# Top-32 attention on one core: scores turned keys-first, and the 32 largest found by two picks and two rounds

**Trace summary.** The page is one execution under the profiler, slowest core; times in us unless marked ns, Lnnn a source line. Parts: engine busy times, 40 slices in busy tenths (PEclk is TensorE's granted clock), DMA queues, the critical chain, the costliest instruction groups (busy, mean ns, idle before and its releaser), DMA issues. The chain is left out here.

```text
span 3428.6 us, 77423 instructions
## 1 busy us (share of the span) xinstructions
PE 2727.2 (80%) x23469; PEld 1888.0 (55%) x23470; DVE 2805.7 (82%) x20098; ACT 1970.0 (57%) x3382; POOL 1826.1 (53%) x1278
## 2 busy tenths in 40 slices
PE   7838888888888888888888888832713999999990
PEld 5514445454544445454545454521603999999990
DVE  6749999999999999999999999944713766667653
ACT  2228888888888888888888888820200222222220
POOL 1017777777777777777777777710153111111107
PEclk9969999999999999999999999965856999999995
DMA  6961121121121111211211212011222112211206
GB/s 204 253 178 32 32 51 42 32 62 32 32 61 32 44 50 32 62 32 32 62 32 39 55 32 61 3 30 33 92 74 92 55 64 69 69 66 68 67 28 193
DMA packets 141983, 220.41 MB, mean 64 GB/s; under 512 B 22432, under 2 KB 103584, under 8 KB 138496
## 3 DMA queue, kind: packets, MB, share of 16 engines
q1 hardware_dynamic: 116608, 171.43, 18.3%
q0 software_dynamic: 9472, 29.37, 2.8%
q10 hardware_dynamic: 15488, 14.68, 1.3%
HBM read 142.02 MB, written 73.40 MB: 63 GB/s over the span
## 5 line engine op out<-in xcount | busy, mean ns | idle before, releaser
L568 DVE MAX8 a_cand<-a_sc 128x8 f32<-128x43 f32 (+1 forms) x12288 | 1682.8, 201 | 42.8 <-ACT a_sc L506 42.6
L640 POOL TENSOR_SCALAR a_low<-a_sc,a_top 128x1024 bf16<-128x1024 f32 x512 | 1456.2, 2844 | 0.0
L513 ACT ACTIVATE a_ex<-a_ps_e,a_nmax 128x1024 f32<-128x1024 f32 x512 | 577.7, 1128 | 149.4 <-PE a_ps_e L418 149.4
L506 ACT COPY a_sc<-a_ps_s 128x1024 f32<-128x1024 f32 x512 | 531.5, 1038 | 187.5 <-PE a_ps_s L406 170.7
L520 ACT COPY a_exT<-a_ps_t 128x512 f32<-128x512 f32 x1024 | 552.5, 602 | 0.3 <-PE a_ps_t L439 0.3
L439 PEld LDWEIGHTS a_ps_t<-a_ident,a_ex 128*128 128x128 f32 x4096 | 478.2, 140 | 102.1 <-ACT a_ex L513 1.0
L439 PE MATMUL a_ps_t<-a_ident,a_ex 128*128 128x128 f32 x4096 | 529.8, 272 | 0.8 <-ACT a_exT L520 0.8
L427 PE MATMUL a_ps_c<-a_low,a_row_of 128*16 128x512 bf16 x1024 | 307.2, 382 | 255.6 <-POOL a_low L640 214.7
L416 PE MATMUL a_ps_e<-a_ks,a_qs 96*128 96x512 bf16 x1024 | 394.3, 385 | 0.0
L418 PE MATMUL a_ps_e<-a_low,a_lowest 128*128 128x512 bf16 x1024 | 390.1, 381 | 0.0
L1292 POOL TENSOR_TENSOR e_wl<-e_raw,e_wh 128x2048 fp32r<-128x2048 f32 x24 | 110.5, 4603 | 519.9 <-DVE e_wh L1429 519.9
(11 more groups left out here) (196 smaller groups left out, 4676.4 us busy)
## 6 DMA issues: line engine op xcount, KB each, us to landing
scr_v<-p_vp SPq DMA_DIRECT2D x32, 512.0 KB, 6.1
a_vs<-scr_v SPq DMA_DIRECT2D x32, 512.0 KB, 5.8
a_mask<-in_mask SPq DMA_DIRECT2D x32, 512.0 KB, 6.6
scr_k<-p_kp SPq DMA_DIRECT2D x96, 128.0 KB, 2.4
a_ks<-scr_k SPq DMA_DIRECT2D x32, 384.0 KB, 4.7
a_qs<-scr_q SPq DMA_DIRECT2D x192, 64.0 KB, 5.2
scr_disp<-a_zeros SPq DMA_DIRECT2D x32, 320.0 KB, 6.9
e_xin<-scr_disp SPq DMA_DIRECT2D x40, 256.0 KB, 2.7
```

Of the source, the lines that this page charges most:

```text
L506: nc.scalar.copy(sc[:, i % 4, :], ps_s[:]).then_inc(copied[u], 1)
L513: nc.scalar.activation(ex[:, s % 2, :], ps_e[:], ACT.Exp, bias=nmax[:, v, s:s + 1]).then_inc(expd, 1)
L568: ins = nc.vector.max(c[:, 8 + n:8 + n + 7 * CH + 1:CH], sc[:, i % 4, pl.cut[n]:pl.cut[n + 1]])
L640: nc.gpsimd.tensor_scalar(low[:, i % 2, :], sc[:, i % 4, :], top[:, u, i, pl.TOPK - 1:pl.TOPK], None, ALU.is_lt).then_inc(lowed, 1)
```

**Starting point.**

- median of 3 runs: 3430.61 us
- the profiled execution: 3430.36 us
- its span (first to last instruction): 3428.6 us
- mean granted clock: 0.931
- busy share of the span: PE 80%, DVE 82%, ACT 57%, POOL 53%

**Computes.**

```python
scores = jnp.einsum('bhqd,bhkd->bhqk', q, k) / jnp.asarray(np.sqrt(DK), (scores_dtype := q.dtype))
scores = jnp.where(mask[:, None] == 0, jnp.asarray(NEG, scores.dtype), scores)
vals, idx = jax.lax.top_k(scores, kk)
p = jax.nn.softmax(vals, axis=-1)
vg = jnp.take_along_axis(v[:, :, None, :, :], idx[..., None], axis=3)
ctx = jnp.einsum('bhqk,bhqkd->bhqd', p, vg)
```

**Modification.** Scores are made as before, two tiles ahead. Work behind the 32nd score goes by heads of four tiles instead of tiles. PE makes the scores a second time with keys as rows (`mark`: 128 keys by 512 queries, two blocks of keys a step), with three more contraction rows: -1 on the side of the keys, and the row maximum in three bf16 terms on the side of the queries (`turn_peak`, `shift`), so the maximum is subtracted in the product. It adds -2^100 where a score is under the 32nd, with pieces of that marker (`side`, now 12 buffers) as weights. The exponential (`exp`) then already lies with keys as rows, and `values` reads it at once; the transposes and their copies are gone. `turn_out` turns and sums four partial outputs in one product with a stacked identity. DVE multiplies by the reciprocal. The square of the mask is gone.

DVE's chain has other widths. First pick: the 8 largest of the 24 chunk maxima. They are replaced in place; second pick: the 8 largest of ranks 1 and 2 (48 wide). After another replace two rounds over all 80 give the remaining 16. The maximum over 120 stands beside them, and links stand at other places. Where one of the 16 picks is under the 32nd score, `find_odd` flags the tile for the repair. The masking of a head begins at step 7 behind its first tile.

Cut to its core (lines that are gone are left out where they are not needed; they stand above):

```diff
+FLOOR = 2.0 ** 100
...
+    SHIFT = 3
+    PAIRS = KB // 2
+    FIRST = 7
+    SIDES = 12
+    END = NT + 12
...
-        cand = sb("a_cand", [P, 2, TILES, NC])
+        side = sb("a_side", [P, SIDES, S2], BF16)
+        pT = sb("a_pT", [P, KB, S])
+        cand = sb("a_cand", [P, 4, NC])
...
+        def head_at(s, after):
+            h, n = divmod(s - after, QT)
+            return (h, n) if 0 <= h < NH else (None, n)
...
+            sp.wait_ge(set0, 4)
+            for I in range(pl.ITER):
+                u = I % 2
+                if I >= 2:
+                    sp.wait_ge(pv_done, 2 * HG * (I - 1))
...
+            def mark(H, n):
+                u, j = H // HG % 2, H % HG
+                if n == 0:
+                    pe.wait_ge(shifted, H + 1)
+                if H or n:
+                    pe.wait_ge(expd, PAIRS * H + n)
+                for i in range(2):
+                    k = 2 * n + i
+                    keys = slice(k * P, (k + 1) * P)
+                    nc.tensor.matmul(ps_e[:, i * S:(i + 1) * S], ks[:, u, j, keys], qs[:, u, j, :], start=True, stop=False)
+                if n == 0:
+                    pe.wait_ge(sided, QT * H + QT)
+                for i in range(2):
+                    k = 2 * n + i
+                    keys = slice(k * P, (k + 1) * P)
+                    for qt in range(QT):
+                        mm = nc.tensor.matmul(ps_e[:, i * S + qt * P:i * S + (qt + 1) * P],
+                                              side[:, (QT * H + qt) % SIDES, keys], big[:], start=False, stop=qt == QT - 1)
+                mm.then_inc(marked, 1)
...
+            def turn_peak(H):
+                pe.wait_ge(peaked, H + 1)
+                if H:
+                    pe.wait_ge(shifted, H)
+                for qt in range(QT):
+                    mm = nc.tensor.matmul(ps_r[KR:KR + SHIFT, qt * P:(qt + 1) * P], peak[:, H % 2, qt, :], identb[:],
+                                          start=True, stop=True, tile_position=(0, KR))
+                mm.then_inc(peak_turned, 1)
+            def values(H, half):
+                u, j = H // HG % 2, H % HG
+                pe.wait_ge(expd, PAIRS * H + 2 * half + 2)
+                if half == 0 and H:
+                    pe.wait_ge(out_sb, H)
+                for c in range(4):
+                    k = 4 * half + c
+                    mm = nc.tensor.matmul(ps_o[VW * c:VW * (c + 1), :], vs[:, u, k, VW * j:VW * (j + 1)], pT[:, k, :],
+                                          start=(half == 0), stop=(half == 1), tile_position=(0, VW * c))
                 mm.then_inc(pv_done, 1)
+            def turn_out(H):
+                pe.wait_ge(out_sb, H + 1)
+                if H:
+                    pe.wait_ge(normed, H)
+                for qt in range(QT):
+                    mm = nc.tensor.matmul(ps_u[:, qt * VW:(qt + 1) * VW], outT[:, H % 2, qt * P:(qt + 1) * P], stack[:],
+                                          start=True, stop=True)
+                mm.then_inc(out_turned, 1)
+            for s in range(-2, END):
+                H, n = head_at(s, FIRST)
+                if H is not None:
+                    mark(H, n)
+                if 0 <= s - 4 < NT:
+                    count(s - 4)
+                H, n = head_at(s, FIRST + 2)
+                if H is not None and n % 2 == 0:
+                    values(H, n // 2)
+                H, n = head_at(s, 5)
+                if H is not None and n == 0:
+                    turn_peak(H)
+                H, n = head_at(s, 13)
+                if H is not None and n == 0:
+                    turn_out(H)
+                if s + 2 < NT:
+                    scores(s + 2)
...
+            def copy(T):
+                act.wait_ge(scored, T + 1)
+                if T >= 4:
+                    act.wait_ge(sided, T - 3)
+                nc.scalar.copy(sc[:, T % 4, :], ps_s[:]).then_inc(copied, 1)
+            def shift(H):
+                u, j = H // HG % 2, H % HG
+                act.wait_ge(peak_turned, H + 1)
+                nc.scalar.copy(qs[KR:KR + SHIFT, u, j, :], ps_r[KR:KR + SHIFT, :]).then_inc(shifted, 1)
+            def exp(H, n):
+                act.wait_ge(marked, PAIRS * H + n + 1)
+                if H:
+                    act.wait_ge(pv_done, 2 * (H - 1) + 1 + n // 2)
+                nc.scalar.activation(pT[:, 2 * n:2 * n + 2, :].rearrange("p k q -> p (k q)"), ps_e[:], ACT.Exp
+                                     ).then_inc(expd, 1)
+            def take_out(H):
+                act.wait_ge(pv_done, 2 * H + 2)
+                if H >= 2:
+                    act.wait_ge(out_turned, H - 1)
+                nc.scalar.copy(outT[:, H % 2, :], ps_o[:]).then_inc(out_sb, 1)
+            def count_mask(I):
+                u = I % 2
+                act.wait_ge(mask_in[u], 16 * (I // 2 + 1))
+                if I:
+                    act.wait_ge(mask_seen, I)
+                nc.scalar.activation(sign[:], mask[:, u], ACT.Sign, accum_out=nonzero[:, I:I + 1]).then_inc(mask_seen, 1)
+            def sum_counts(I):
+                act.wait_ge(counted, I + 1)
+                if I:
+                    act.wait_ge(summed, I)
+                nc.scalar.activation(counts[:], ps_c[0:TILES, :], ACT.Copy, accum_out=lows[:, I:I + 1]).then_inc(summed, 1)
+            for s in range(-1, END):
+                if s + 1 < NT:
+                    copy(s + 1)
+                H, n = head_at(s, 6)
+                if H is not None and n == 0:
+                    shift(H)
+                H, n = head_at(s, FIRST)
+                if H is not None:
+                    exp(H, n)
+                H, n = head_at(s, 12)
+                if H is not None and n == 0:
+                    take_out(H)
+                I, i = divmod(s - 4, TILES)
+                if i == TILES - 1 and 0 <= I < pl.ITER:
+                    sum_counts(I)
+                I, i = divmod(s, TILES)
+                if i == 9 and I < pl.ITER:
+                    count_mask(I)
...
+            SLOTS = 8
+            def chunks(T, n0, n1):
+                c = cand[:, T % 4, :]
                 for n in range(n0, n1):
+                    ins = nc.vector.max(c[:, 8 + n:8 + n + 7 * CH + 1:CH], sc[:, T % 4, pl.cut[n]:pl.cut[n + 1]])
                 if n1 == CH:
+                    ins.then_inc(chunked, 1)
+            def pick(T, r):
+                if r == 0:
+                    dve.wait_ge(chunked, T + 1)
                 else:
+                    dve.wait_ge(culled, 3 * T + 1)
+                nc.vector.max(top[:, T // TILES % 2, T % TILES, 8 * r:8 * r + 8], cand[:, T % 4, 8:8 + (r + 1) * CH]
+                              ).then_inc(picked, 1)
+            def best_of_rest(T):
+                c = cand[:, T % 4, :]
+                nc.vector.max(c[:, 0:8], c[:, 8 + NA:NC]).then_inc(rested, 1)
+            def cull(T, r):
+                m = top[:, T // TILES % 2, T % TILES, 8 * r:8 * r + 8]
+                if r < 2:
+                    dve.wait_ge(picked, 2 * T + r + 1)
+                    c = cand[:, T % 4, 8:8 + (r + 1) * CH]
+                else:
+                    dve.wait_ge(topped, 2 * T + 1)
+                    c = cand[:, T % 4, 0:8 + NA]
+                nc.vector.match_replace(c, m, c, TAKEN).then_inc(culled, 1)
+            def round_of(T, r):
+                if r == 2:
+                    dve.wait_ge(rested, T + 1)
+                dve.wait_ge(culled, 3 * T + r)
+                nc.vector.max(top[:, T // TILES % 2, T % TILES, 8 * r:8 * r + 8], cand[:, T % 4, 0:8 + NA]).then_inc(topped, 1)
+            def invert(H):
+                dve.wait_ge(out_turned, H + 1)
+                nc.vector.reciprocal(rden[:, H % 2, :], ps_u[:, 0:QT * VW].rearrange("p (t c) -> p t c", c=VW)[:, :, DK]
+                                     ).then_inc(recip, 1)
+            def normalise(H):
+                I, j = H // HG, H % HG
+                dve.wait_ge(recip, H + 1)
+                nc.vector.tensor_tensor(attn[:, I * QT:(I + 1) * QT, j * DK:(j + 1) * DK],
+                                        ps_u[:, 0:QT * VW].rearrange("p (t c) -> p t c", c=VW)[:, :, 0:DK],
+                                        rden[:, H % 2, :].unsqueeze(2).broadcast_to([P, QT, DK]), ALU.mult
+                                        ).then_inc(normed, 1)
+            for s in range(END):
+                if s < NT:
+                    dve.wait_ge(copied, s + 1)
+                H, n = head_at(s, 14)
+                for p in range(SLOTS):
+                    if s < NT:
+                        chunks(s, CH * p // SLOTS, CH * (p + 1) // SLOTS)
+                    if H is not None and n == 0 and p == 1:
+                        invert(H)
+                    if H is not None and n == 0 and p == 4:
+                        normalise(H)
+                    T = s - 1
+                    if 0 <= T < NT:
+                        if p == 0:
+                            if T % TILES == 0 and T >= 2 * TILES:
```

(91 more changed lines are left out.)

265 lines of the change are left out of this document (72 added, 193 removed).

**Estimate beforehand.** DVE was taken as the bound, full throughout attention at 3.909 us a tile. From 3430.36 us, less 90 (chain), plus 19 (normalising), 7 (start), 4 (end) and 1 (repair), came 3371 us, range 3352 to 3408.

**Outcome.** The edit saved 1.8% of the run time.

The changed kernel takes 3369.89 us (median of 4 runs, 3367.16 to 3371.16) against 3430.94 us (4 runs) beside it: a ratio of 0.9819, 95% interval 0.9804 to 0.9833. The forecast was 3371 us, range 3352 to 3408. The profiled execution took 3371.16 us with a span of 3369.4.

What follows compares the result with a forecast made beforehand.

Steps and rivals of the forecast that it cites:

- The bound: In attention, DVE alone has no slack: busy 499.99 of 500 us, 3.909 us a tile, 2001 us of the 3428.6 us span.
- The chain's price: DVE's narrower maxima and replaces remove 176 elements a tile at 1.0 ns: 90 us saved over 512 tiles, bounds 61 to 95.
- The low slope of 0.86: DVE's price per element in ns from 43 to 80 wide, used for the low bound of 61 us saved.
- The double wait: DVE's wait for rest and cull before the third maximum, costed at nothing.
- Normalising: Its move from ACT to DVE adds one multiply a head at 0.15 us: 19 us added, 18 to 28.
- ACT, PE and POOL hidden: Per tile ACT 2.4, PE 2.6 to 3.2 and POOL 3.4 us fit under DVE's 3.77; removed ACT work returns nothing.
- Start, end, repair: POOL's fill before the first scores adds 7 us, the end of attention 4 (-2 to +10), redoing flagged tiles 1 (0 to 2).
- No tile was flagged for a pick: Rival in the repair: picks outside the 32 flag more tiles at 24 us each; two give 3419 us; chance 0.03.
- The sum: Whole kernel: 3430.36 - 90 + 19 + 7 + 4 + 1 = 3371 us; with all bounds, 3355 to 3417.
- The price by count: Rival on DVE: an instruction costs by its count, not its width, giving 3461 us; chance 0.03.
- PE's granted clock: Rival: PE with more idle time drops to the 1.2 GHz level and becomes the bound, 3988 us if throughout; chance 0.07.
- DVE's wait for score copies: Rival: POOL frees buffers late or a head's first mark holds score matmuls up; about 3400 us, 3380 to 3425; chance 0.13.

Runs made afterwards that it cites:

- the chain alone: The kernel before with only the new DVE chain and its low-pick flag; transposes, copies and normalising on ACT stay: 3344.78 us, ratio 0.9745.
- the outputs' copy moved alone: The changed kernel with masking one tile earlier (step 6 for 7) and outputs copied out one step earlier (11 for 12): 3373.8 us, ratio 0.9826.
- the repeated measurement: The changed kernel, unaltered, measured again as the base for small differences: 3370.19 us, ratio 0.9817 against the kernel before.

**Why the prediction was right.**

- **The bound.** DVE was full before, is full after, and is full in the kernel without the maximum over 120. Shown.
- **The chain's price.** Taken at 1.0 ns, 90 us; measured 1.05 ns, 0.184 x 512 = 94 us. The low slope of 0.86, from the chunk maxima to those over 80, was no fair end: after, a chunk of 43 lasts 215 ns and a pick of 48 lasts 213, so chunks lie above the line of the others ((247 - 188) / 56 = 1.05 ns from 24 to 80). That they write their eight results with a stride is a possible cause that no run tested. In starts, which are what a tile pays, the chunk isn't above the line: 0.31 / 3 = 0.103 us, against 0.08 for 24 and 19 x 1.05 ns more, 0.10.
- **The double wait.** Put at nothing, rightly: DVE's idle time before the rounds over 80 is 1.3 of 1000 us (L598).
- **Normalising.** Mis-sized: 19 us, measured 14. The step that failed is the lower bound "reciprocal plus 60 elements = 0.14 us", which is above the measured 0.12. Which of its two parts is too dear here, the reciprocal's 0.08 or the elements at 1 ns, no run tells.
- **ACT, PE and POOL hidden.** Right; the relief of ACT and PE brought nothing, as the chain alone shows. The eight masking matmuls of a step start 0.055 us apart in the stretch read at full clock (1000.86 to 1001.25 us), the lower price. POOL's 3.4 us a tile was too much: 408 of 500 us is 3.07.
- **Start, end, repair.** 7, 4 and 1 us forecast; the fill took 6.92, the end 4.03 more, the repair 1.7 more before its first tile and 1 more in its five. The end's parts were not all right: the rest of the chain took 1.9 us for 3. No tile was flagged for a pick: five are redone, as before.
- **The sum.** A tile is 0.153 us shorter, 78 us over 512; with 6.9 + 4.0 + 2.7 added this leaves some 64 us. The spans differ by 59.2: the stages ahead of attention and behind the repair make up the other 5. The tiles thus gave 78 us for the 71 forecast, and all else took 19 for 12: that the forecast came within 2 us is in part luck, an accident of errors that cancel.
- **Rivals.** The price by count falls with the old chain put back. The Trainium skill (VectorE: DVE Perf Modes, "The DRAIN you can't avoid") says that the next instruction waits for an empty pipe, but also that one that is not held starts earlier; the prediction left this second half out. The rows agree with the second half: DVE's picks start 0.08 to 0.14 us ahead of the next instruction and last 0.20 to 0.26. PE's granted clock did sink, to 0.95, and to 0.85 to 0.93 in the runs with earlier masking. But PE kept room (at 0.85, with the outputs' copy moved alone, it was busy for 420 of 500 us, and the time was that of the changed kernel within the intervals), so the clock didn't decide. DVE's wait for score copies is real with the masking one tile earlier, for another reason than I gave, and absent here.

**What to carry to other kernels.**

When one engine is full for the whole of a stage, price a change by that engine's distances from start to start, and expect nothing for relief anywhere else. Split a change that has two halves: here the narrow picks bring 88 us by themselves and the new layout takes some 25 of them back. When a step is moved in a queue written by hand, look also at the small copies of the work before it that stand in the same queue.

**What the runs showed that was not expected.**

The durations of DVE's instructions vary between executions while the pace doesn't. Over the whole of attention the changed kernel's chunk maxima lasted 214 ns in its first profile and 286 in that of the repeated measurement:

```profile
L564 DVE MAX8 a_cand<-a_sc 128x8 f32<-128x43 f32 x8192 | 1305.7, 214 | 0.0
```

```profile
L564 DVE MAX8 a_cand<-a_sc 128x8 f32<-128x43 f32 x8192 | 1592.5, 286 | 0.0
```

The second execution's tile took (2166.5 - 247.3) / 511 = 3.756 us, the same as the first. Busy time and durations of overlapping instructions are therefore no measure of what they cost. And the exponential of 128x1024 took 1029 ns without a bias for each row, against 1128 with it; the score copy beside it is 26 ns shorter too, and no run changed the bias alone, so the cause isn't shown. DVE kept the pace, so this gave nothing back.
